# One step more between weighing and collecting in the last edge pass of a graph network

## The diff under test

The collects move from offsets 19 and 20 to 20 and 21, the adds from 20 and 21 to 21 and 22, the rescale from 19 to 20. The weighing stays at 18, and so does all else. The loop runs one step longer. The order of the calls within the body is the same.

```diff
-        LAST_STEP = 2 * (QUADS - 1) + 21
+        LAST_STEP = 2 * (QUADS - 1) + 22
...
-                    for q in quads_at(s, 19):
+                    for q in quads_at(s, 20):
                         collect(4 * q)
                         collect(4 * q + 1)
-                    for q in quads_at(s, 20):
+                    for q in quads_at(s, 21):
                         collect(4 * q + 2)
                         collect(4 * q + 3)
...
                 for s in range(LAST_STEP + 1):
-                    for q in quads_at(s, 20):
+                    for q in quads_at(s, 21):
                         add(4 * q)
-                    for q in quads_at(s, 21):
+                    for q in quads_at(s, 22):
                         add(4 * q + 2)
                     if filled_by_dve(s) and s < PAIR_STEPS:
                         fill(s)
                     for q in quads_at(s, 2):
                         scale_soft(q)
-                    for q in quads_at(s, 20):
+                    for q in quads_at(s, 21):
                         add(4 * q + 1)
-                    for q in quads_at(s, 21):
+                    for q in quads_at(s, 22):
                         add(4 * q + 3)
                     for q in quads_at(s, 3):
                         reduce_soft(q)
-                    for g in groups_at(s, 19):
+                    for g in groups_at(s, 20):
                         if g >= 1:
                             rescale(g)
```

## What the kernel has to compute

```python
s = x_l[src] + x_r[dst] + e_feat
s = jax.nn.leaky_relu(s, NEG_SLOPE)
alpha = jnp.einsum('ehc,hc->eh', s, att)
amax = jax.ops.segment_max(alpha, dst, num_segments=n)
ex = jnp.exp(alpha - amax[dst])
denom = jax.ops.segment_sum(ex, dst, num_segments=n)
alpha = ex / (denom[dst] + 1e-16)
out = jax.ops.segment_sum(alpha[..., None] * x_l[src], dst, num_segments=n)
```

## Baseline

| | |
|---|---|
| median of 3 runs | 1918.62 us (1916.61 to 1919.56) |
| profiled execution | 1919.27 us, its span 1916.7 us |
| weighings of the pass on VectorE, first to last start | 1219.1 to 1836.7 us |
| busy share of the span | TensorE 73%, VectorE 74%, ScalarE 40%, GpSimd 56% |
| busy from 1400 to 1600 us | TensorE 187.99, VectorE 189.89, ScalarE 119.42, GpSimd 146.92 us |

### Its profile

The page is one execution under the profiler, slowest core; times in us unless marked ns, Lnnn a source line. Parts: engine busy times, 40 slices in busy tenths (PEclk is TensorE's granted clock), DMA queues, the critical chain, the costliest instruction groups (busy, mean ns, idle before and its releaser), DMA issues. The chain is left out here.

```text
span 1916.7 us, 36826 instructions
## 1 busy us (share of the span) xinstructions
PE 1391.1 (73%) x8139; PEld 951.2 (50%) x8139; DVE 1414.4 (74%) x3631; ACT 758.5 (40%) x2340; POOL 1082.2 (56%) x1237
## 2 busy tenths in 40 slices
PE   1755528757777777766773678999999999999930
PEld 1645527424433333333342446677777677777620
DVE  4878777945555555555565665799999999999888
ACT  0422217621111111111172562465565566556543
POOL 3255500057777777777607307577777777777243
PEclk9555555877677777777785788999999999999975
DMA  4667600167777777777624226466676666666321
GB/s 108 183 181 191 191 20 12 55 184 232 222 222 218 228 217 226 218 225 206 185 74 92 84 64 168 131 194 189 194 195 192 195 192 191 194 190 194 94 94 56
DMA packets 329526, 311.72 MB, mean 163 GB/s; under 512 B 172657, under 2 KB 266886, under 8 KB 328477
## 3 DMA queue, kind: packets, MB, share of 16 engines
q1 hardware_dynamic: 268221, 168.93, 31.1%
q0 software_dynamic: 45328, 123.85, 23.3%
q10 hardware_dynamic: 15808, 17.04, 2.6%
HBM read 230.84 MB, written 78.75 MB: 162 GB/s over the span
## 5 line engine op out<-in xcount | busy, mean ns | idle before, releaser
L1862 POOL DMA_INDIRECT arena<-l_table,src_idx x440 | 463.7, 1054 | 249.4 <-issue 101.4
L1199 POOL DMA_INDIRECT arena<-gcn_table,src_idx x440 | 421.0, 957 | 292.6 <-POOLq L1064 154.4
L1304 PE MATMUL banks<-arena,onehot 128*128 128x272 f32 x880 | 369.2, 554 | 156.3 <-DVE onehot L1315 54.4
L1350 DVE TENSOR_TENSOR acc<-acc,banks 128x272 f32 x440 | 192.4, 437 | 228.3 <-PE banks L1304 220.9
L1304 PEld LDWEIGHTS banks<-arena,onehot 128*128 128x128 f32 x880 | 198.5, 256 | 297.8 <-issue 95.9
L2034 ACT ACTIVATE x<-banks 128x512 f32<-128x512 f32 (+1 forms) x233 | 138.1, 593 | 274.9 <-PE banks L1941 131.1
L1258 ACT ACTIVATE place_ring<-banks,ones 128x512 bf16<-128x512 f32 x110 | 75.6, 687 | 426.3 <-PE banks L1290 423.6
L1935 PE MATMUL banks<-xr_parts,place_ring 128*128 x1320 | 218.7, 276 | 18.3 <-DMA place_ring<-places_d 10.1
L2080 ACT ACTIVATE x<-arena,wbuf 128x64 f32<-128x64 f32 x880 | 222.2, 341 | 2.3 <-PE banks L2004 1.5
L2235 DVE TENSOR_TENSOR acc<-acc,banks 128x264 f32 x440 | 184.9, 420 | 25.8 <-DVE acc L2235 14.3
L1941 PE MATMUL banks<-arena,ident 128*128 128x260 f32 x660 | 199.7, 384 | 0.0
(11 more groups left out here) (375 smaller groups left out, 2369.3 us busy)
## 6 DMA issues: line engine op xcount, KB each, us to landing
onehots_d<-onehot SPq DMA_DIRECT2D x110, 256.0 KB, 2.7
onehot<-onehots_d SPq DMA_DIRECT2D x56, 256.0 KB
acc<-src_rows_d SPq DMA_DIRECT2D x110, 128.0 KB, 3.7
acc<-dst_rows_d SPq DMA_DIRECT2D x110, 128.0 KB, 4.2
places_d<-place_ring SPq DMA_DIRECT2D x110, 128.0 KB, 3.5
place_ring<-places_d SPq DMA_DIRECT2D x110, 128.0 KB
place_ring<-attr_parts_d SPq DMA_DIRECT2D x440, 32.0 KB
x<-onehots_d SPq DMA_DIRECT2D x54, 256.0 KB
```

The lines of the kernel that those rows point to most:

```text
L1199: pool.indirect_dma_start(g_ring[:, t % RING, 0:FEAT], None, gcn_table, bass.IndirectOffsetOnAxis(ap=src_idx[:, t:t + 1], axis=0)).then_in ...
L1304: pe.matmul(bank[u % ACC_BANKS][:, 0:GCN_COLS], onehot[:, u, :], g_ring[:, u, :], start=True, stop=True).then_inc(summed1, 1)
L1350: dve.tensor_tensor(into, into, bank[t % ACC_BANKS][:, 0:GCN_COLS], ALU.add).then_inc(added1, 1)
L1862: pool.indirect_dma_start(slots[:, t % SLOTS, :], None, l3_table, bass.IndirectOffsetOnAxis(ap=src_idx[:, t:t + 1], axis=0)).then_inc(rows ...
```

## On the chip

Change in run time: +1.3%.

The changed kernel takes 1944.61 us (median of 4 runs, 1941.07 to 1947.86), the kernel before on the same chip 1919.09 us (4 runs): a ratio of 1.013, with a 95% interval of 1.0115 to 1.0146. It is slower by 25.5 us. The profiled execution took 1945.74 us, its span 1942.9 us where it was 1916.7 us.

A forecast was written before the change was run, and what follows sets the result against it. The prediction took VectorE to bound the pass over the edge tiles. Uncovered reads add 23 us and 2 us come back, so 1918.6 + 21 is 1939.6 us, between 1931 and 1944 in 8 cases of 10.

The forecast's parts named there:

- main mechanism: VectorE's pass over edge tiles: rescale moves directly behind the add, reads of 20 tile numbers lose cover, plus 23 us.
- VectorE sets the pace of the pass: Pass over the edge tiles: VectorE is busy 189.9 of 200 us, TensorE 188.0, so VectorE sets the pace.
- from the end of the add to the rescale it is 1.60 us: VectorE, last add to rescale: 1.60 us before the change, all but 0.45 us covered; 1.6 us idle after.
- 20 rescales lose 1.15 us each: VectorE before the rescales: idle grows from 0.45 to 1.6 us each, 1.15 us x 20 = 23 us.
- 2 us come back as TensorE falls less behind: VectorE's waits for TensorE at the fill: 2 us of 3.7 us estimated to come back.
- the one that the sum left out: End of the pass: the prediction's sum had no term for its growth.
- The other side: Pass over edge tiles: TensorE paces it, longer lag halves its idle, near 1900 us; chance of faster by over 0.2%: 0.06.

## Review

### Why the prediction was right in its main mechanism and too low in its sum

The main cause of the outcome is the one that was forecast. The change moved the once-in-a-group rescale directly behind the last add. The rescale waits for that add and only then reads 20 tile numbers into registers, and nothing on VectorE covers the reading any more. Idle time before the 21 rescales went from 10.6 to 33.5 us, on an engine busy for 546 of 580 us of the pass's main part (from the first weighing to the last reduction; what follows up to the next block is called its end). With that order alone, and no longer lag, the kernel took 21.3 us more than before; with the reads moved ahead of the add, behind the scaling of 1.23 us, and the longer lag kept, it took only 4.3 us more. The change as a whole cost 25.5 us (95% interval 22.1 to 28.0), the forecast had 21.

Point by point:

- That VectorE sets the pace of the pass: right. Each uncovered 1.15 us came out in the spacing of the rescales as about 1 us (from the first rescale to the twentieth it is 541.97 us before, 1253.33 to 1795.30, or 28.5 us each, and 560.19 us after, 1254.20 to 1814.39, or 29.5 us each). With the rescale put behind the weighing, which covers 0.6 us of the reading, 11.8 us of the 25.5 came back.
- That from the end of the add to the rescale it is 1.60 us whether the reduction stands between or not, so that 20 rescales lose 1.15 us each: right. Each of the 21 idle times after the change is 1.59 to 1.61 us, and in total they grew by 22.9 us. The Trainium skill, "Perfetto Trace Analysis", section "DVE / Act Engine Instruction", says that the sequencer pushes an instruction of VectorE into a wait queue and is then free for the next, while its section "Sequencer-only Instruction" has a sequencer instruction's wait in the sequencer itself. The traces agree: reads placed behind the scaling left no idle before the add, reads placed behind a wait for the add left 1.60 us.
- That 2 us come back as TensorE falls less behind: too small. The main part of the pass grew by 18.35 us, not 22.9, so 4.5 us came back. The rows show 2.1 us less of VectorE waiting for collects in the main part and 0.6 us less before the fill (both rows and the window are of one execution each); 2.1 us are less busy time, of which about 1 us is not saved but moved, as two adds went from the main part into the end. Some two thirds of what comes back is not owed to the lag: the kernel with the rescale put ahead of the reduction and no longer lag has a main part 20.2 us longer for 23.4 us more of idle, so 3.2 us came back there too.
- The step that failed is the one that the sum left out: the end of the pass. I put its growth at nothing, without a reason, and it grew from 42.05 to 51.01 us, by 8.96. When TensorE had only collects left, it idled between them, and then its granted clock was 0.50 for about 17 us, with the work on the nodes' own edges in them. With TensorE's idle time filled by eight extra matmuls the clock there stayed at 1.00, the end shrank to 45.06 us, and the kernel cost 19.3 us over before instead of 25.5. So about 6 us of the 9 are clock. The other 3 us are the longer lag without the clock: two more adds in the end, 0.9 us, and 1.9 us more of VectorE waiting for collects. The uncovered reads are not what makes the end long: with the reads covered and the longer lag kept it was still 50.86 us, and with the reads uncovered and no longer lag it was 42.11 us. The Trainium skill, "TensorE: Matmul & The Clock Gate", section "What's actually happening", says that the gate has two states, half and full clock; the rows agree, with 0.50 and 1.00 in the stretches that lie wholly in one.
- The sum by terms: 22.9 - 4.55 + 8.96 - 1.09 (the pass began earlier) is 26.2 us, the difference of the two spans; the forecast had 23 - 2 = 21 us. The time of 1944.6 us missed the upper bound of 1944 us by 0.6 us, less than the spread of its own runs (1941.07 to 1947.86 us); without the end's 9.0 us it would have lain well inside. That it came so near is in part luck: 2.5 us more came back than was forecast, which made up for some of the 9.0 us left out.
- The other side, that TensorE paces the pass and the lag frees it, does not hold: with the reads covered and the longer lag kept the main part was 4.5 us shorter than before, but the idle time before its rescales had fallen by 4.8 us (9.0 to 4.2), so nothing is left for the lag to have given, and the whole kernel was 4.3 us slower.

### What to carry to other kernels

Shifting a stage of a software pipeline by an odd number of steps changes its neighbours on the engine, so look at what each block will stand behind, not only at the distance between stages. Register reads behind a wait have a price of their own (here 1.60 us from the add to the rescale with 20 reads between them, and 0.21 us without): issue them behind a long instruction that does not need them, ahead of the wait. And put the end of the loop into the sum: there an engine that was full in mid-pass runs out of other work, idles, and can lose its clock as well.

### What the runs showed of the hardware that I had not expected

The clock stayed low far longer than the idle time that came before it. After the change TensorE's granted clock was 0.50 from about 1814.5 to 1831 us, though the engine was fully busy from 1820 us on. Windows of the kernel after:

```profile
1814.00:1816.00 2.00, 0.00 (x0) 0.00 (x0) 1.53 (x4) 0.00 (x0) 0.00 (x0) 0.59 0.00 0
1820.00:1826.00 6.00, 6.00 (x18) 3.38 (x17) 1.23 (x4) 0.36 (x1) 0.00 (x0) 0.50 0.00 0
1830.00:1831.00 1.00, 1.00 (x8) 0.41 (x7) 0.89 (x3) 0.97 (x5) 0.00 (x0) 0.50 0.62 193
1832.00:1833.00 1.00, 1.00 (x7) 0.65 (x6) 0.51 (x2) 0.00 (x0) 0.00 (x0) 1.00 0.00 0
```

The length of the low stretch does not follow the longest idle time ahead of it or in its first microseconds. Beside each other, for the kernels without the filling:

| kernel | idle times of TensorE at the seam, us | time at 0.50, about, us | end of the pass, us |
|---|---|---|---|
| before | 0.19, 1.87, 1.15 | 3.5 | 42.05 |
| no longer lag, rescale ahead of the reduction | 0.19, 3.02, 0.41 | 7 | 42.11 |
| longer lag, reads moved ahead of the add | 0.33, 0.80, 0.59, 1.09, 0.59 | 14, and 7 later on | 50.86 |
| longer lag, rescale behind the weighing | 0.33, 0.80, 0.59, 1.87, 0.58 | 14 | 49.25 |
| longer lag, the change | 0.33, 0.80, 0.59, 2.47, 0.34 | 17 | 51.01 |

The three kernels with the longer lag have the long stretches and the long ends. What decides between the lengths the runs do not tell.

Unexpected too was that the reads of 20 numbers, which behind a wait take 1.60 us with the way from the add's end and to the rescale, left no idle time at all when they stood behind an instruction of 1.24 us. Of the 1.60 us, 0.21 remain when the reads are elsewhere, so 1.4 us by my estimate are the reads. Whether they are shorter than the instruction they stood behind, or began before it did, no run took apart.
